# Binning an edge list in columns of 128 rows, with the first scatters in the binning block

## What was changed

The source list is binned as 128 partitions by 391 columns. The 48 places beyond the 50,000 edges carry the key 3125, which belongs to no block, and go to spare rows behind the list. Its records are packed while the counts go through TensorE. In the source block GpSimd waits for the slots and scatters the first 48 columns; the other 343 run in the destination block. The source records carry no edge attributes any more, and the source slots are written straight to `slots`, without a block of their own. The destination list is binned as before.

```diff
+SC = -(-EDGES // P)
+HEAD = 48
...
-    return m.bufb[:B, 0:EC * PF] if key == "src" else m.lists["dst"][:B, 0:EC * PF]
+    return m.bufb[:, 0:SC * PF] if key == "src" else m.lists["dst"][:B, 0:EC * PF]
...
+def scatter_records(pool, m, key, c0, c1, sent):
     pay = records(m, key)
+    rows = pay.shape[0]
+    for c in range(c0, c1):
+        pool.indirect_dma_start(
+            out=m.ldram[key], out_offset=bass.IndirectOffsetOnAxis(ap=m.slots[:rows, c:c + 1], axis=0),
+            in_=pay[:, c * PF:(c + 1) * PF], in_offset=None).then_inc(sent, 16)
+    pool.wait_ge(sent, 16 * (c1 - c0))
...
+    rows, cols = (B, EC) if key == "dst" else (P, SC)
+    inputs = ("dst", "src") if key == "dst" else ("by_src", "by_src_dst")
...
-                if run:
-                    run.sync(sp)
+                if other_list:
+
+                    sp.wait_ge(sent, 16 * (SC - HEAD))
+                    sp.dma_start(m.lists[other_list][:, :],
+                                 m.ldram[other_list][0:P * NT, :].rearrange("(p c) f -> p (c f)", p=P)
+                                 ).then_inc(listed, 16)
+                    sp.wait_ge(listed, 16)
 
             @block.gpsimd
             def _(pool):
-                if run:
-                    run.pool(pool)
+                if other_list:
+                    scatter_records(pool, m, other_list, HEAD, SC, sent)
+                else:
+                    pool.wait_ge(prefilled, 16)
+                    pool.wait_ge(packed, 2)
+                    pool.wait_ge(slotted, 1)
+                    scatter_records(pool, m, key, 0, HEAD, sent)
...
+                if key == "src":
+                    v.tensor_copy(payv[:, :, 0].bitcast(I32), othi).then_inc(packed, 1)
+                    v.tensor_copy(payv[:, :, 1], W["lo"]).then_inc(packed, 1)
                 v.wait_ge(prefixed, 1)
...
-                v.tensor_copy(slot_new, W["slot"])
+                if key == "dst":
+                    v.tensor_copy(slot_new, W["slot"])
+                else:
+                    spare = m.cst[:, C_TILE:C_TILE + SC]
+                    link(v.tensor_scalar(W["tmp"], spare, float(P * NT), None, ALU.add))
+                    link(v.scalar_tensor_tensor(W["tmp"], W["hi"], float(NBLK), W["tmp"], ALU.is_ge, ALU.mult))
+                    link(v.tensor_tensor(W["slot"], W["slot"], W["tmp"], ALU.add))
+                    v.tensor_copy(m.slots[:, 0:SC], W["slot"]).then_inc(slotted, 1)
...
-    with nc.cleanup_on_exit():
-        with nc.Block() as block:
-            @block.vector
-            def _(v):
-                v.tensor_copy(m.slots[:B, 0:EC], slot_new)
+    if key == "dst":
+        with nc.cleanup_on_exit():
+            with nc.Block() as block:
+                @block.vector
+                def _(v):
+                    v.tensor_copy(m.slots[:B, 0:EC], slot_new)
...
+    spare = P * SC - EDGES
+    arr["by_src"] = np.concatenate([v["src"], np.full(spare, NODES, np.int32)]).reshape(P, SC)
+    arr["by_src_dst"] = np.concatenate([v["dst"], np.zeros(spare, np.int32)]).reshape(P, SC)
```

More of the change, by code:

```diff
@@ L50 @@
 C_ROW = C_STEP + max(STEPS.values())
-C_END = C_ROW + 1
+C_BELOW = C_ROW + 1
+C_END = C_BELOW + P
 ROWS = ["L0_gnn_b0", "L0_gnn_g0", "L0_gnn_beta0", "L0_gnn_b1", "L0_gnn_g1", "L0_gnn_beta1", "L1_gnn_b3",
@@ L164, in build @@
     m.units = sb("units", [1, UNITS[1]], I32)
-    m.ldram = {k: nc.dram_tensor(f"edges_{k}", (P * NT, PF), F32, kind="Internal").ap() for k in ("src", "dst")}
+    m.ldram = {k: nc.dram_tensor(f"edges_{k}", (P * NT + n, PF), F32, kind="Internal").ap()
+               for k, n in (("src", NT), ("dst", 0))}
     m.lsorted = nc.dram_tensor("edges_sorted", (2 * P * NT, PF), F32, kind="Internal").ap()
@@ L220, in _ @@
                 sp.wait_ge(loaded, 64)
-class Scatter:
-    pass
 def records(m, key):
-    return m.bufb[:B, 0:EC * PF] if key == "src" else m.lists["dst"][:B, 0:EC * PF]
-def scatter_records(m, key, r0=0, r1=EC // EU):
-    sent = m.sem("sent")
-    listed = m.sem("listed")
+    return m.bufb[:, 0:SC * PF] if key == "src" else m.lists["dst"][:B, 0:EC * PF]
+def scatter_records(pool, m, key, c0, c1, sent):
     pay = records(m, key)
[L237 to L254, removed]
+    rows = pay.shape[0]
[4 more added lines that the diff above has]
+    pool.wait_ge(sent, 16 * (c1 - c0))
 def meanwhile(m, rounds):
@@ L261, in also @@
         m.placed = r0 + rounds
-        block.gpsimd(scatter_records(m, "dst", r0, m.placed).pool)
+        sent = m.sem("sent")
+        block.gpsimd(lambda pool: scatter_records(pool, m, "dst", r0 * EU, m.placed * EU, sent))
     return also
@@ L273, in _ @@
         def _(sp):
-            sp.dma_start(m.lists["dst"][:, :], m.ldram["dst"].rearrange("(p c) f -> p (c f)", p=P)
+            sp.dma_start(m.lists["dst"][:, :], m.ldram["dst"][0:P * NT, :].rearrange("(p c) f -> p (c f)", p=P)
                          ).then_inc(listed, 16)
@@ L297, in bin_slots @@
 def bin_slots(nc, m, key, other_list):
-    other = "dst" if key == "src" else "src"
     count_degree = key == "dst"
+    rows, cols = (B, EC) if key == "dst" else (P, SC)
+    inputs = ("dst", "src") if key == "dst" else ("by_src", "by_src_dst")
     with nc.cleanup_on_exit():
         sb, sem = m.sb, m.sem
-        wa = m.bufa[:B, :]
+        wa = m.bufa[:rows, :]
         names = ["key", "hi", "lo", "onehot", "scan", "tmp", "rank", "zero", "slot"]
[L307 to L313, removed]
+        W = {n: wa[:, i * cols:(i + 1) * cols] for i, n in enumerate(names)}
+        keyi = wa[:, 9 * cols:10 * cols].bitcast(I32)
+        othi = wa[:, 10 * cols:11 * cols].bitcast(I32)
+        iq = wa[:, 11 * cols:12 * cols].bitcast(I32)
+        iq2 = wa[:, 12 * cols:13 * cols].bitcast(I32)
+        attr = wa[:, 13 * cols:16 * cols]
+        slot_new = wa[:, 16 * cols:17 * cols].bitcast(I32)
         pay = records(m, key)
@@ L318, in bin_slots @@
         cnt, tot, tiles, tstart, base, ti = [small[:, 32 * i:32 * i + NBLK] for i in range(6)]
-        cnt, base, ti = cnt[:B], base[:B], ti[:B]
+        cnt, base, ti = cnt[:rows], base[:rows], ti[:rows]
         tii, none = small[:, 192:192 + NBLK].bitcast(I32), small[:, 224:224 + NBLK]
@@ L324, in bin_slots @@
         blkf = blkall[0:1, :]
-        banki = wa[0:1, 17 * EC:17 * EC + NT].bitcast(I32)
-        endf = wa[0:1, 19 * EC:19 * EC + 32]
+        banki = wa[0:1, 17 * cols:17 * cols + NT].bitcast(I32)
+        endf = wa[0:1, 19 * cols:19 * cols + 32]
         ps, pd = m.psum("ps"), m.psum("pd")
-        iota = m.cst[:B, C_IOTA:C_IOTA + NBLK]
+        iota = m.cst[:rows, C_IOTA:C_IOTA + NBLK]
         edges_in, filled, steps, counted = sem("edges_in"), sem("filled"), sem("steps"), sem("counted")
@@ L334, in bin_slots @@
         zeros = m.bufb[:, 6750:6750 + CLEAR // P * D]
-        run = scatter_records(m, other_list) if other_list else None
+        sent, listed, slotted, packed = sem("sent"), sem("listed"), sem("slotted"), sem("packed")
         with nc.Block() as block:
@@ L338, in _ @@
             def _(sp):
-                sp.dma_start(keyi, m.a[key]).then_inc(edges_in, 16)
-                sp.dma_start(othi, m.a[other]).then_inc(edges_in, 16)
-                sp.dma_start(attr, m.a["attr"]).then_inc(edges_in, 16)
+                sp.dma_start(keyi, m.a[inputs[0]]).then_inc(edges_in, 16)
+                sp.dma_start(othi, m.a[inputs[1]]).then_inc(edges_in, 16)
+                if key == "dst":
+                    sp.dma_start(attr, m.a["attr"]).then_inc(edges_in, 16)
                 if clear_tokens:
@@ L349, in _ @@
                 sp.wait_ge(filled, 1)
-                sp.dma_start(m.ldram[key].rearrange("(p c) f -> p (c f)", p=P), fill).then_inc(prefilled, 16)
+                sp.dma_start(m.ldram[key][0:P * NT, :].rearrange("(p c) f -> p (c f)", p=P), fill).then_inc(prefilled, 16)
                 if key == "dst":
@@ L367, in _ @@
                 pe.wait_ge(counted, 1)
-                pe.matmul(ps[:B, 0:NBLK], m.cst[:B, C_STRICT:C_STRICT + B], cnt, start=True, stop=True)
-                pe.matmul(ps[:, 32:32 + NBLK], m.cst[:B, C_ONE:C_ONE + P], cnt, start=True,
+                pe.matmul(ps[:rows, 0:NBLK], m.cst[:rows, C_BELOW:C_BELOW + rows], cnt, start=True, stop=True)
+                pe.matmul(ps[:, 32:32 + NBLK], m.cst[:rows, C_ONE:C_ONE + P], cnt, start=True,
                           stop=True).then_inc(prefixed, 1)
@@ L396, in _ @@
                 link(v.memset(pay, 0.0))
-                v.wait_ge(edges_in, 48)
+                v.wait_ge(edges_in, 48 if key == "dst" else 32)
                 link(v.tensor_copy(W["key"], keyi))
                 link(v.tensor_scalar(W["hi"], W["key"], float(B), None, ALU.is_ge))
-                for b in range(2, NBLK):
+                for b in range(2, NBLK if key == "dst" else NBLK + 1):
                     link(v.scalar_tensor_tensor(W["hi"], W["key"], float(B * b), W["hi"], ALU.is_ge, ALU.add))
@@ L408, in _ @@
```

(17 more changed lines are left out.)

## The computation

```
edge_index = jnp.stack([src, dst])
x = x + _L0_gnn_ref(_layernorm(x, axis=-1), edge_index, ...)
...
row, col = (edge_index[0], edge_index[1])       # src, dst
neigh = x[col]
agg = jax.ops.segment_sum(neigh, row, num_segments=n)
deg = jax.ops.segment_sum(jnp.ones((row.shape[0],), x.dtype), row, num_segments=n)
```

## The kernel as it stood

| what | value |
|---|---|
| median of 3 runs | 9443.9 us (9427.59 to 9463.92) |
| profiled execution, own time | 9457.89 us |
| span of its trace | 9456.1 us |
| GpSimd (POOL) busy | 5501.6 us, 58% |
| TensorE (PE) busy | 5005.2 us, 53% |
| VectorE (DVE) busy | 3012.3 us, 32% |
| scatters of the source list (L242) | 400, 503.8 us busy |

### One profiled run, no edit

How to read it: one execution, slowest core, us unless ns; L and a number is a source line. 1 busy time by engine, 2 the same in 40 slices (tenths; PEclk the granted TensorE clock), 3 DMA queues, 4 the chain that set the end, 5 groups by cost and what they waited for, 6 DMA issues and landing times. The chain is left out here.

```text
span 9456.1 us, 79926 instructions
## 1 busy us (share of the span) xinstructions
PE 5005.2 (53%) x17334; PEld 3458.2 (37%) x17335; DVE 3012.3 (32%) x8688; ACT 1819.6 (19%) x4291; POOL 5501.6 (58%) x5318
## 2 busy tenths in 40 slices
PE   0010563653724666576463838846569945255454
PEld 0010342432414553233342634424347744233344
DVE  6840002004035652001002037864441143244501
ACT  0000431331100002334331213320013311100011
POOL 0876776776775775575675737647720047567322
PEclk9999776775866767898776969976769955567577
DMA  1101332331313440673332630003310000033154
GB/s 52 41 3 27 105 105 45 105 105 13 109 37 117 137 112 9 183 210 99 99 105 60 202 93 3 3 6 101 101 34 13 7 16 2 1 87 99 46 162 138
DMA packets 383247, 708.00 MB, mean 75 GB/s; under 512 B 145814, under 2 KB 235484, under 8 KB 379895
## 3 DMA queue, kind: packets, MB, share of 16 engines
q0 software_dynamic: 250624, 477.16, 19.7%
q1 hardware_dynamic: 132343, 227.59, 7.1%
HBM read 618.69 MB, written 84.54 MB: 74 GB/s over the span
## 5 line engine op out<-in xcount | busy, mean ns | idle before, releaser
L760 PE MATMUL ps<-bufb 128*125 128x257 f32 (+2 forms) x3328 | 1332.0, 560 | 1423.6 <-ACT bufb L654 616.8
L637 POOL DMA_INDIRECT bufb<-table,list_dst x1248 | 1280.4, 1026 | 548.3 <-issue 361.6
L760 PEld LDWEIGHTS ps<-bufb 128*125 128x125 f32 x3328 | 784.2, 247 | 1970.8 <-issue 1846.6
L637 POOL DMA_INDIRECT bufb<-tablea,list_dst x832 | 797.1, 958 | 1122.6 <-DVEq L2307 732.0
L637 POOL DMA_INDIRECT bufa<-table,list_dst x832 | 842.8, 1013 | 413.7 <-issue 252.8
L2607 PE MATMUL ps<-list_src,bufa 128*125 128x264 f32 x1664 | 663.6, 566 | 595.5 <-DVE bufa L661 456.8
L637 POOL DMA_INDIRECT bufb<-table,list_src x832 | 786.7, 946 | 319.0 <-issue 244.6
L2607 PEld LDWEIGHTS ps<-list_src,bufa 128*125 128x125 f32 x1664 | 434.9, 274 | 823.1 <-issue 721.5
L242 POOL DMA_INDIRECT edges_src<-bufb,slots x400 | 503.8, 1259 | 363.2 <-ACTq L336 221.4
L242 POOL DMA_INDIRECT edges_dst<-list_dst,slots x400 | 545.3, 1363 | 216.4 <-issue 131.4
L290 POOL DMA_INDIRECT edges_sorted<-list_dst,slots x416 | 398.6, 958 | 307.0 <-issue 130.2
(11 more groups left out here) (455 smaller groups left out, 8616.4 us busy)
## 6 DMA issues: line engine op xcount, KB each, us to landing
bufb<-in_L_ffn_W SPq DMA_DIRECT2D x128, 512.0 KB, 4.6
bufa<-lows SPq DMA_DIRECT2D x52, 512.0 KB, 4.1
bufb<-table,list_dst POOLq DMA_INDIRECT x1248, 3.3
bufb<-in_L_ffn_W SPq DMA_DIRECT2D x16, 1024.0 KB, 8.6
bufb<-tokens SPq DMA_DIRECT2D x64, 256.0 KB
answers<-bufb SPq DMA_DIRECT2D x64, 256.0 KB, 2.1
bufb<-table,list_src POOLq DMA_INDIRECT x832, 2.7
bufb<-tablea,list_dst POOLq DMA_INDIRECT x832, 2.3
```

Of the source, the lines that this page charges most:

```text
L637: pool.indirect_dma_start(out=rows(t % RT), out_offset=None, in_=table, in_offset=bass.IndirectOffsetOnAxis(ap=lst[:, t, 0:1].bitcast(I32) ...
L760: pe.matmul(ps[:B, ds(banks.at[j], W)], onehot[:, j, :], rows[:, j, :], start=False, stop=False, skip_group_check=True).then_inc(summed, 1)
```

## Measured

The kernel now needs 1.5% less time.

The changed kernel takes 9304.98 us (median of 8 runs, 9292.43 to 9310.17) beside 9445.94 us for the kernel before (8 runs, 9427.59 to 9463.92). The ratio is 0.985, with a 95% interval of 0.9839 to 0.9861: 141 us or 1.5% less, inside the predicted range and a little past its 9318.

What follows compares the result with a forecast made beforehand. GpSimd's scatters were taken to bound the start of the kernel: the second block near 262 us plus 479 for 343 scatters ends near 741 against 867.5, 126 us gained, giving 9318 us, between 9290 and 9355.

Steps and rivals of the forecast that it cites:

- GpSimd sets the pace and VectorE waits: Start of the kernel: GpSimd's scatters run about 645 us, to 866.3; VectorE's destination binning ends near 573 and waits.
- 128 rows cost 1.26 us a piece instead of 1.49: Source scatters: 0.958 us for 128 rows, against 1.19 for 125, each plus 0.30 of issue.
- The first scatter near 192 us, the second block near 262: Source block: 48 scatters start near 192 us, take about 66, and delay the second block from 221 to near 262.
- the 4 that the sum allowed: End of the source block: landing of the 48 first scatters and block change, 4 us, before the second block.
- 343 scatters in 479 us, 1.56 us each beside busy VectorE: Destination block: the remaining 343 scatters take 479 us, 115 of them in the first 180 us at 1.56.
- The prediction's later pitches: Destination block after its first 180 us: 75 scatters in the next 100 us, then 153 at 1.30 us.
- VectorE only shifts, by 41 us, to end near 614: Destination block: VectorE's binning moves 41 us later, ends near 614 us and still does not bind.
- 126 us gained in the stage, the stages behind merely earlier: End of the scatters: GpSimd done near 741 us against 867.5, 126 us gained; later stages keep their work, only earlier.
- The strongest way to the other side: Beside VectorE all 391 scatters keep 1.79 us; GpSimd ends at 896, kernel takes 9472 us; chance of slower 0.02.

## Afterwards

### Why the prediction held, and the step that missed

The main cause of the 141 us is the row count of the scatters. Where GpSimd runs alone, a scatter of 125 rows takes it 1.19 us and one of 128 rows 0.96, each with 0.30 us of issue, and GpSimd's row of 400 scatters was what ended the binning stage. With the rows put back to 125 and the early start kept, the next stage began at 855.3 us instead of 743.7, and the kernel was 0.4% faster than before instead of 1.5%. With 128 rows and no early start it began at 763.0, 1.3% faster. So the rows, with the nine scatters fewer that they allow, are worth 112 to 115 us of the stage's 134.7 and the early start 19 to 23.

Point by point:

- *GpSimd sets the pace and VectorE waits.* Right: VectorE was idle for 303 us at the end of the stage before and for 151 after.
- *128 rows cost 1.26 us a piece instead of 1.49.* Right, and read from another stage's line of the same kernel: where GpSimd runs alone, 80 scatters fit in 100 us, 1.25 each. The prediction took the price without knowing what makes it. Two kernels that gave the last 88 scatters 20 different row counts show it: times and packet sizes fit records that go to as many DMA engines as the largest divisor of the row count up to 16, and GpSimd's time goes by the largest share, about 13 ns a row above some 0.85 us (from 8 rows and 0.96 us, 127 rows and 2.54 us; the farthest count, 124 rows, lies 0.05 above). Why GpSimd pays by that share no run shows. The Trainium skill, page "DMA: Bandwidth & Descriptors", section "Why a DMA increments its semaphore by 16 and not by 1", states this choice of engines, with 127 partitions giving 1 and 100 giving 10. These scatters agree: 127 rows took 2.54 us and 100 rows 0.99.
- *The first scatter near 192 us, the second block near 262.* Measured 190.4 and 259.6. The end of the 48 first scatters and the change of block idled GpSimd for 7.1 us, more than the 4 that the sum allowed, but the 48 themselves took 62 us instead of 66: VectorE's last operations in that block stretched only about one scatter in four, to 1.26 us, and only until 216 us.
- *343 scatters in 479 us, 1.56 us each beside busy VectorE.* They took 473.5 (259.6 to 733.1). The 1.56 is 1.26 and the 0.30 us by which busy VectorE stretched a 125-row scatter (1.79 instead of 1.49). One addition for the whole stretch was the wrong shape: while VectorE counts the edges of each block, the durations alternate 1.65 and 1.13, a pitch of 1.70; in the first 30 us of the block, and while VectorE works out the table of the blocks (420 to 440 us), most scatters take 0.96. The prediction's later pitches, 75 scatters in 100 us (1.33) and then 1.30, stood above its own 1.26 without a row; measured were 1.28 from 500 to 600 us and 1.25 from 600 to 700. These errors nearly cancel, so part of the near agreement is luck.
- *VectorE only shifts, by 41 us, to end near 614.* This step missed: it ended at 591, 23 us sooner. Counted from the block's first scatter, its binning took 331 us beside 128-row scatters, with the early start and without it; beside 125-row ones it took 352 before, and 353 with those rows put back. So the shorter scatters hold VectorE up less. It changed nothing in the time, as VectorE was not last.
- *126 us gained in the stage, the stages behind merely earlier.* The stage gave 134.7. The prediction was 9 us short there, and 9304.98 us beside its 9318 holds some chance too: of the 141 between the medians, the 6 left lie within the 22 us by which the unchanged rest of the kernel varies from trace to trace (8556.8 to 8578.6).
- *The strongest way to the other side, all scatters at 1.79 us beside VectorE, and the kernel 28 us slower.* It did not come: even the window with the longest pitch, 300 to 400 us, held 61 scatters, 1.64 each, and 500 to 600, where VectorE was 90% busy, held 78, 1.28 each. So VectorE's busy share alone does not set how far a scatter stretches.

### What to carry to other kernels

Where GpSimd's indirect DMAs bind, count their rows: a row count with a large divisor up to 16 was cheap (128, 126, 120 and 112 rows took 0.95 to 1.00 us), 125 took 1.18 us and 127 took 2.54. Padding with dummy records into spare rows can then pay: here 48 of them, with the 128 rows that they made possible, moved the end of the stage by 112 us. Early work in a block that otherwise ends sooner pays if its engine is the one that ends the next block: the first block grew by 41 us here (from 218.4 us to 259.6), and the next stage still began 19 us sooner (743.7 instead of 763.0).

### What the runs showed of the hardware that was not expected

A scatter with an awkward row count also sends packets that carry none of its records. With 125 rows the packets fit five engines with 25 records each, and eleven more packets of 100 bytes went out with every scatter. In 30 us of scatters the 16 DMA engines were 8.9% busy, of which 5.7 points are these 100-byte packets, beside 2.7% in all for 128 rows at the same 3 GB/s.

GpSimd's scatters and VectorE's operations stretch each other. In the destination block, the tensor-scalar operation on 125 x 400 elements takes 788 ns beside 125-row scatters and 565 beside 128-row ones, and 430 where GpSimd is idle. First a row of the timeline of the kernel before in its source block, where GpSimd is idle (start, duration in us):

```profile
63.58 0.43 DVE L407 TENSOR_SCALAR bufa<-bufa,cst 125x400 f32<-125x400 f32 x1 [0.26 <-DVE bufa L403]
```

The lines of the binning windows beside the scatters, first the kernel before and then the changed one (count, busy us, mean ns):

```profile
L407 DVE TENSOR_SCALAR bufa<-bufa,cst 125x400 f32<-125x400 f32 x25 | 19.7, 788 | 10.5 <-DVE bufa L411 10.3 <-DVE bufa L403 0.2
```

```profile
L406 DVE TENSOR_SCALAR bufa<-bufa,cst 125x400 f32<-125x400 f32 x25 | 14.1, 565 | 10.5 <-DVE bufa L410 10.2 <-DVE bufa L402 0.2
```

The two-input operations beside them (L411 before, L410 after) stay at 574 ns in both. The Trainium skill, page "SBUF — State Buffer", section "Who interferes with whom", says that tensor-scalar operations can take a port pair which VectorE shares with GpSimd, and that whoever comes second is blocked. The 788 and 565 ns beside 430 agree with that for VectorE, and the 1.65 us scatters beside 0.96 for GpSimd.
